# Copies of Q and K rows on every fourth partition instead of on 16 neighbouring ones

**Trace summary.** One profiled execution on the slowest core, in us unless ns is written; L12 is line 12 of the kernel. 1 busy time (PEld: TensorE's weight loads), 2 busy tenths in 40 slices (PEclk: granted clock), 3 DMA queues, 4 the chain that ended last, 5 costly groups with the idle time before them and its releaser, 6 DMA issues.

```text
span 644.7 us, 11306 instructions
## 1 busy us (share of the span) xinstructions
PE 516.9 (80%) x3472; PEld 405.3 (63%) x3473; DVE 326.7 (51%) x746; ACT 229.0 (36%) x372; POOL 256.1 (40%) x422
## 2 busy tenths in 40 slices
PE   3614979797979798999799995099999999999700
PEld 3313646465656565665466563089999999999700
DVE  6415646565656565534775544034454444444346
ACT  7200435253535354575423332023332332333100
POOL 6730020416161616133047777413443343343454
PEclk9955789897979797999999998589999999999955
DMA  5799492919594949320561113357777777777183
GB/s 149 112 112 121 154 111 38 109 29 128 109 133 87 129 104 133 73 84 17 195 206 51 54 50 116 103 213 268 266 254 287 269 259 279 277 257 265 71 278 117
DMA packets 64154, 97.74 MB, mean 152 GB/s; under 512 B 7895, under 2 KB 44670, under 8 KB 63998
## 3 DMA queue, kind: packets, MB, share of 16 engines
q1 hardware_dynamic: 55198, 76.53, 49.7%
q0 software_dynamic: 6016, 14.31, 8.6%
q10 hardware_dynamic: 2912, 6.56, 3.1%
HBM read 21.98 MB, written 16.40 MB: 60 GB/s over the span
## 4 chain that ended last, share of the span: by engine, by line
PE 57%; DMA 13%; POOL 11%; DVE 7%; issue 6%; SPq 3%; ACT 1%; ACTq 1%; DVEq 0%; POOLq 0%
PE ps_b L1708 10%; POOL rows_sorted L636 10%; PE ps_mx L1680 9%; PE ps_s L1680 9%; PE ps_o L1462 8%; PE ps_s L1443 5%; DMA KS<-h2T 5%; PE ps_mx L1414 4%; DMA QS<-m_lo 3%; DMA KS<-split_k_lo 3%; SPq L393 3%; PE ps_o L1672 1%; PE ps_a L1511 1%; PE ps_b L1486 1%; DVE y_in L269 1%
## 5 line engine op out<-in xcount | busy, mean ns | idle before, releaser
L657 POOL DMA_INDIRECT results<-x_all x76 | 72.7, 957 | 127.2 <-DVE x_all L1113 115.6
L728 DVE TENSOR_REDUCE mx<-ps_mx 128x4 f32<-128x1024 f32 x60 | 73.2, 1221 | 83.7 <-PE ps_mx L1414 83.5
L1185 ACT ACTIVATE probs<-ps_s 128x1024 f32<-128x1024 f32 x64 | 65.5, 1023 | 98.1 <-PE ps_s L1443 98.0
L1414 PE MATMUL ps_mx<-KS,QS 96*128 96x256 f32 x240 | 53.3, 352 | 45.6 <-DMA KS<-split_k_lo 35.4
L1333 ACT ACTIVATE act_g<-ps_mx 128x512 f32<-128x512 f32 x76 | 45.5, 598 | 113.9 <-PE ps_mx L1680 113.0
L1107 DVE TENSOR_TENSOR hid<-act_g,ps_s 128x512 f32<-128x512 f32 x76 | 52.2, 687 | 64.7 <-PE ps_s L1680 64.7
L1414 PEld LDWEIGHTS ps_mx<-KS,QS 96*128 96x128 f32 x240 | 39.0, 224 | 61.3 <-issue 46.7
L636 POOL DMA_INDIRECT rows_sorted<-x_all,pos x64 | 62.9, 983 | 34.9 <-issue 18.6
L1462 PE MATMUL ps_o<-probs,V 128*32 128x256 f32 x512 | 76.2, 422 | 0.0
L1708 PE MATMUL ps_b<-w_down,hid 128*128 x608 | 74.2, 275 | 0.9 <-DVE x_all L1113 0.9
L1680 PE MATMUL ps_mx<-rowsT,h2T 128*128 128x256 f32 x456 | 71.5, 293 | 2.3 <-DVE rowsT L1100 2.1
(11 more groups left out here) (252 smaller groups left out, 720.6 us busy)
## 6 DMA issues: line engine op xcount, KB each, us to landing
h2T<-w_gate SPq DMA_DIRECT2D x38, 512.0 KB, 3.0
h2T<-w_up SPq DMA_DIRECT2D x38, 512.0 KB, 3.9
x_all<-rows_sorted SPq DMA_DIRECT2D x38, 130.0 KB, 2.3
rows_sorted<-pad_row POOLq DMA_DIRECT2D x4, 1216.0 KB, 15.4
y_in<-results SPq DMA_DIRECT2D x4, 1024.0 KB, 10.0
QS<-split_q_hi SPq DMA_DIRECT2D x24, 128.0 KB, 4.5
KS<-split_k_hi SPq DMA_DIRECT2D x24, 128.0 KB, 5.0
QS<-split_q_lo SPq DMA_DIRECT2D x24, 128.0 KB, 6.1
```

The lines of the kernel that those rows point to most:

```text
L657: pool.indirect_dma_start(results, bass.IndirectOffsetOnAxis(ap=rows_in[k][:, m, ID_COL:ID_COL + 1].bitcast(U32), axis=0), y_rows[k][:, m, ...
L728: dve.tensor_reduce(mx[h][:, c // 2, 4 * (c % 2):4 * (c % 2) + 4], bank, AX.X, ALU.max)\
L1185: act.activation(probs[c % 2][:, :, :, :], ps_s[:, :, :, :], ACT.Exp).then_inc(s["exp_done"], 1)
L1414: last = pe.matmul(bank[:, k, :], QS[p.par][0:M_ROW, hd, q0:q0 + P], KS[p.par][0:M_ROW, hd, h * S:h * S + S], start=True, stop=True)
```

**Timings so far.**

| what | before |
|---|---|
| time, median of 3 | 642.0 us (641.13 to 642.39) |
| profiled execution, its own time | 646.37 us |
| its span | 644.7 us |
| TensorE busy | 516.9 us (80%) |
| VectorE busy | 326.7 us (51%) |
| ScalarE busy | 229.0 us (36%) |
| chain that ended last | PE 57%, DMA 13%, POOL 11%, DVE 7%, issue 6% |
| of it, DMA KS<-h2T / QS<-m_lo / KS<-split_k_lo | 5% / 3% / 3% |
| expert weights, SBUF to SBUF over 128 partitions, 512 KB | 3.0 us to landing |
| QS<-split_q_lo, SBUF to SBUF onto 16 partitions, 128 KB | 6.1 us to landing |

**Task.**

```python
h = _layernorm(x) * (1 + ca) + sa                      # x: 16 x 256 x 128
q = _lin(_lin(h, wq_w, wq_b), vq_w, vq_b)
k = _lin(_lin(h, wk_w, wk_b), vk_w, vk_b)
q = q.reshape(b, s, hc, H).transpose(2, 0, 1, 3)       # hc = 8 heads, H = 16
k = k.reshape(b, s, hc, H).transpose(2, 0, 1, 3)
scores = jnp.einsum('cbqh,cbkh->cbqk', q, k) / scale   # a sum over the 16 rows of a head
attn = jax.nn.softmax(scores, axis=-1)
...
x = x + ga * attention
h = _layernorm(x) * (1 + cb) + sb
x = x + gb * (mixture of the top 2 of 7 experts, plus the shared expert)
```

**Modification.** The destination of each Q and K copy is now partitions r, r + 4, ..., r + 60 instead of 16r to 16r + 15. QS and KS get the same arrangement, partitions 0 to 63 are filled as before, and the sum over partitions is the same.

```diff
                     for r in reps:
-                        sp.dma_start(dst[p.par][HD * r:HD * r + HD, :, t0:t0 + tn].bitcast(F32),
+                        sp.dma_start(dst[p.par][r:4 * HD:4, :, t0:t0 + tn].bitcast(F32),
                                      split_of(p)[src][:, t0:t0 + tn].bitcast(F32)).then_inc(ready_for, DMA)
```

**Effect.** New time over old: 0.9355, so faster.

| what | before | after |
|---|---|---|
| time, median of 4 | 642.19 us (641.13 to 643.04) | 600.74 us (599.62 to 604.09) |
| ratio | | 0.9355 (95% interval 0.9326 to 0.9384) |
| profiled execution, its own time | 646.37 us | 604.09 us |
| its span | 644.7 us | 602.4 us |
| TensorE busy, instructions | 516.9 us, x3472 | 505.9 us, x3472 |

A forecast was written before the change was run, and what follows sets the result against it. It took transfers, the Q and K copies onto 16 neighbouring partitions, to set the pace; 16 us at the start, 15 us of waits and 7 us of clock make 38 us, so 642 less 38 is 604 us, range 592 to 622.

The forecast's parts named there:

- Doubling the rate: Q and K copies: spreading destinations over 64 partitions was assumed to double the rate to about 210 GB/s, bounded by 348.
- The start, 16 us: At the start, 4 MB of copies take 20 us instead of 40, less about 4 us lost again: 16 us saved.
- both terms: At the start: copying falls from 40 to 20 us, and about 4 us is lost to the first pair's maxima.
- Copies arriving before TensorE asks: In the steady pairs, next-pair copies arrive early, the 2.91 us wait goes, and scores wait only for the maximum row.
- the 22 us of the pairs: In the six steady pairs: 15 us from shorter waits plus 7 us from matmuls at a higher clock.
- 15 us of shorter waits: In six steady pairs, the maximum row comes up to 3.7 us sooner, of which 2.5 us each was counted.
- The clock term: Matmuls after shorter gaps partly stay at the higher clock, about 1.2 us a pair, or 7 us.
- The rest untouched: The routed experts, after 300 us, were expected to stay unchanged.

**Why the prediction was right, and which step missed.**

The prediction was 604 us with a range of 592 to 622; 600.7 us were measured.

**The main cause.** Sixteen neighbouring partitions take in a copy at about 105 GB/s, and 16 rows on every fourth partition take it in at 197 GB/s. That is the cause of the whole gain: the edit moves the copies' rows and nothing else, and with every second partition of 32 the rate was 197 GB/s again and the time 603.1 us. Putting only the first two pairs' copies on the new rows gave 15.1 us, putting only the later pairs' copies there gave 26.2 us, and together they make 41.3 of the 41.5 us.

**Doubling the rate.** The prediction took the old rate as 105 GB/s and assumed about 210, as an estimate from the crowding of neighbours. 197 GB/s was measured. Right in kind and nearly in size. (It gave the old slices as 100 to 125 GB/s; they read 100 to 127.)

**The start, 16 us.** It reasoned that 20 us of copying go away and about 4 are lost to the first pair's maxima. From the first copy's issue to the first scores the time fell from 41.5 to 26.4 us, 15.1 us. The landing of the last of these copies came 17.2 us sooner (40.6 us after the first issue before, 23.4 us now), and 2.1 us of that were lost again; there the chain now alternates between the maxima's matmuls and their 1.24 us reductions. Right, with both terms a little too large.

**Copies arriving before TensorE asks: this step failed for the later pairs.** The prediction said that in the six steady pairs the copies are there before TensorE asks, so that only the maximum row is waited for, and it put the other transfers of that time at nothing. The wait that it had looked at did go: the kernel before waited 2.9 to 3.4 us in each of these pairs for the copies of the pair's first half, and the changed one never does. In the early pairs that was all: there the maximum row takes 1.95 us instead of 5.58, and the time from one pair to the next falls from 30.7 to 24.3 us. But from 132 us on a new wait stands in each of four pairs, for the last K copy of the second half, which the old kernel never waited for. The timeline of the changed kernel shows it (start us, us, engine, line, operation, idle before and what ended it):

```profile
134.55 0.73 PE L1414 MATMUL ps_mx<-KS,QS 96*128 96x256 f32 x4 [2.73 <-DMA KS<-split_k_lo]
...
164.16 0.73 PE L1414 MATMUL ps_mx<-KS,QS 96*128 96x256 f32 x4 [1.98 <-DMA KS<-split_k_lo]
...
193.26 1.12 PE L1414 MATMUL ps_mx<-KS,QS 96*128 96x256 f32 x4 [1.74 <-DMA KS<-split_k_lo]
...
222.49 0.74 PE L1414 MATMUL ps_mx<-KS,QS 96*128 96x256 f32 x4 [2.79 <-DMA KS<-split_k_lo]
```

The copy that ends the third of these waits stands in the chain with 10.37 us, against a median of 2.7 us for copies of its kind. Stores of GpSimd that fill a table in DRAM with padding, 1216 KB and 12.0 us to landing each, are in flight beside it. With all of them moved ahead of the pairs, the sum of gaps 3 to 6 (from one pair's output step to the next, seven gaps in all) fell from 112.95 to 97.05 us, by 15.9 us (the whole kernel was slower for it, 622.3 us, as the stores then held up its start). In the old kernel the same move changed that sum from 116.91 to 116.36 us only. There too the stores slowed the copies of the second half, from 8.4 to 9.0 us to 13.2 to 14.0 us, but a pair took 31 to 33 us, and the copies were there before TensorE came to them. How the two kinds of transfers share the engines was not isolated.

**How the 22 us of the pairs were split.** The prediction counted 15 us of shorter waits and 7 us of matmuls at the higher clock. Between the first scores and the shared expert 23.1 us went, near the 22, but the split was the other way round. TensorE's idle time fell by 9.8 us, and its busy time for the same matmuls by 13.3 us. By stretch (us; the seven gaps run from one pair's output step to the next, and in the changed kernel the stores can lengthen gaps 3 to 6; gap 7, 16.3 us in both kernels, is in the last row only):

| stretch | idle before | idle after | busy before | busy after | granted clock |
|---|---|---|---|---|---|
| first scores to first output step | 4.5 | 1.0 | 37.85 | 35.05 | 0.84, then 0.91 |
| gaps 1 and 2 | 7.5 | 1.1 | 54.72 | 48.19 | 0.89, then 1.00 |
| gaps 3 to 6 | 9.9 | 9.9 | 106.98 | 103.01 | 0.88, then 0.94 |
| all, to the shared expert | 22.6 | 12.8 | 210.21 | 196.91 | 0.88, then 0.95 |

In gaps 3 to 6 the idle time did not fall at all: the new waits took back what the old ones had given, and the 4 us gained there are all clock. Gap 6 by itself grew, from 20.0 to 25.2 us. The clock term was about half of what was measured, the waits brought a third less than counted, and the two errors offset each other. That the sum came out near is luck in this part. The clock follows the waits: in the old kernel four score matmuls took 1.22 us behind a wait of 2.91 us, in an early pair of the changed one, with no wait for copies ahead, 0.74 us, and behind its new wait of 2.73 us 1.23 us again:

```profile
135.44 1.23 PE L1443 MATMUL ps_s<-QS,KS 98*128 98x256 f32 x4
```

**The rest untouched.** From the shared expert on the profiled executions take 346.8 and 346.1 us. Right.

**What to carry to other kernels.**

When a copy lands on few partitions and the rate in the DMA view stays flat far below what other loads reach, look at which partitions it writes: rows of a contraction can lie in any order, as long as both operands use the same one, and here every second partition gave the same rate as every fourth. Once such copies are no longer the limit, look again at everything that was hidden beside them: the padding stores cost the kernel with slow copies half a microsecond at most, and the one with fast copies 15.9 us over the same four gaps. A wait that goes away in front of matmuls also gives back clock, here 13.3 us against 9.8 us of idle time.

**What the runs showed of the hardware.**

The time that an engine needs to issue a transfer is not fixed: in these traces it grew where many bytes were still on their way. The load of the shared expert's gate weights, issued by SyncE behind all copies of the first two pairs, took 8.43 us to issue in the old kernel, 1.62 us in the changed one, and 32.30 us in the old one with the padding stores of GpSimd moved beside it. In the later pairs, with these stores in flight, SyncE's copy issues of 0.60 us are drawn out too, as its timeline at 119 us of the changed kernel shows (start us, us, line, copies):

```profile
119.03 0.60 SPq L393 DMA_DIRECT2D QS<-split_q_hi  x1
119.67 2.96 SPq L393 DMA_DIRECT2D KS<-split_k_hi  x2
122.68 3.66 SPq L393 DMA_DIRECT2D QS<-split_q_lo  x2
126.38 3.66 SPq L393 DMA_DIRECT2D KS<-split_k_lo  x2
```

Two copies take 3.66 us to issue instead of 1.24, and the maximum rows stand behind them in program order. So in the later pairs part of the chain is SyncE itself: SPq has 8% of the changed kernel's chain, against 3% before. With the stores moved ahead of the pairs, two copies take 1.2 to 1.3 us to issue there, but for one at 2.15. What it is that holds the issues up is not shown.
